# Scattering token rows into expert order during attention, with expert tiles loaded by plain transfers

## The chip, the cores and the metric

One NeuronCore of a Trainium2 chip runs the whole program. The metric is the device time in microseconds (µs) of one execution. The engines are TensorE (PE, matrix products; PEld are its weight loads), VectorE (DVE), ScalarE (ACT), GpSimd (POOL) and SyncE (SP); each runs its own list of instructions in the order in which it is written, and they hand work to each other by semaphores. SP, ACT and POOL also issue DMA transfers. Only POOL issues indirect ones here, which gather or scatter rows by a list of row numbers.

## What is computed

One transformer block on 16 sequences of 64 tokens (1,024 tokens of width 256), in float32. First layer norm and cross attention with 16 heads over a compressed context, added to the input; then layer norm and a mixture of experts, added again:

```python
x = x + xattn(layernorm(x), ctx_512, Wq, w_kc_q, w_kc_kv, W_qr, W_kr, Wo)
h = layernorm(x)
scores = softmax(h @ router_w.T + expert_bias)        # 16 experts
top_w, top_idx = top_k(scores, 4); top_w /= sum(top_w)
out[k] = (silu(h @ gate_proj[k]) * (h @ up_proj[k])) @ down_proj[k]   # 256 -> 224 -> 256
x = x + sum(out[top_idx] * top_w)
```

The kernel computes an expert only for the tokens that chose it: 4,096 pairs of token and expert, sorted by expert and cut into tiles of 128 rows. Each expert's last tile is partly empty. With these inputs 39 tiles are used.

## The kernel before

**Attention.** The 1,024 tokens are 8 tiles of 128, two sequences (b = 0 and 1) in each. A software pipeline handles in `step(i)` the scores and softmax of tile i, the output projection and second layer norm of tile i−1, and the router of tile i−2. On PE a step is: `score(i)`, `route(i-2)` (transposes of the normalized rows), half of `project(i-1)`, `logits(i-2)`, the other half, `ranks(i-2)` and `invert(i-3)`, then `transposed(i, 0)`, `query(i+1, 0, ·)`, `transposed(i, 1)`, `query(i+1, 1, ·)`, `attend(i)`. `transposed(i, b)` (L985) needs DVE's `norm(i, b)` (a reciprocal, L598, and a product, L600); `attend(i)` (L1002) needs ACT's copy `pt(i, b)` of both transposes. On DVE a step is: `rank(i-3)`, two maxima, `router(i-2)` (L636 and following), `norm(i, 0)`, `residual(i-1)` (L613 to L619), `norm(i, 1)`, `norm2(i-1)`, `weights(i-2)`, `tally(i-2)`.

**Sorting.** The normalized rows and their 16 expert weights are stored in token order to `rows` in DRAM. For each pair the kernel computes a place in expert order; PE turns the places into an inverse list (`invert`, with one-hot matrices made by DVE's `rank_rows`). After attention a table says which expert each tile belongs to, and `SLOT` holds for each tile the 128 token numbers.

**Experts.** Tiles are numbered g. Every engine runs `steps`, one entry per tile, written for four tiles (`UN = 4`) and repeated by a loop; from the second repetition on, each entry stands inside an `If` on the number of tiles used. For step k the order on each engine is:

- POOL: `gather(k+3)` (L320: an indirect DMA from `rows` into one of four buffers `XG`), then `add(k-2)` (L329: an indirect DMA that adds the 128 finished rows to `out` for even tiles, to a second array `odd` for odd ones; a wait makes it follow the landing of the add two tiles earlier).
- PE: `turn(k+1)` (L1125: transposes of the rows), `gate_up(k)` (L1136), `turn_act(k-1)` (L1149), `down(k-2)` (L1160).
- ACT: `rows_t(k+1)`, `index(k+1)` (L493: copies the token numbers that POOL needs into one of four buffers `IDX`), `silu(k)` (L513), `act_t(k-1)`.
- DVE: `weight(k+1)` (L820), `product(k)` (L829), `weigh(k-2)` (L839: scales the output rows and signals `scaled`).

`index(k+1)` carries in its second column the numbers for `add(k-1)`. It may overwrite its buffer once the add that read the old contents has landed; that is the add of tile k−5, by `n = nth_add(q, k - UN - BEHIND)`, called with k+1, where `nth_add(q, j)` is the semaphore's value after the add of tile j of its parity.

**End.** When the last add has landed, one DMA issued by POOL (L350) adds `odd` to `out` in DRAM.

Of the kernel before, what the change touches and what calls it, by code (L numbers as in the profile page):

```python
# [16 lines left out]
P = 128  # L17
# [10 lines left out]
XR = D + E  # L28
NT = (B * S * TOPK - E) // P + E
UN = 4  # L30
AHEAD = 3
BEHIND = 2
NG = -(-(NT + 1) // UN)
# [4 lines left out]
    int(v) for v in np.cumsum([0, P, DC, DC, 2, P, T, E * E, 1, P]))  # L38


def build(nc, x, ctxd, const, wqrp, wkrb, kcqT_a, kcqp_b, wq, kckv, woT, rwT, bias, wgu, wd, out):
    with ExitStack() as es:
# [17 lines left out]
        IOTAP = CN[:, C_IOTA:C_IOTA + P]  # L60
        STEP = CN[:, C_STEP:C_STEP + T]
# [37 lines left out]
        XE = sb("XE", [P, XR])  # L99
        XN2 = XE[:, 0:D]  # L100
# [15 lines left out]
        IOTAH = sb("IOTAH", [P, P], F16)  # L116
# [4 lines left out]
        RK4 = sb("RK4", [P, TOPK])  # L121
        RI4 = sb("RI4", [P, TOPK], I32)
        J4 = sb("J4", [P, TOPK], I32)
        S4I = sb("S4I", [P, TOPK], I32)
        S4F = sb("S4F", [P, TOPK])
        EJ4 = sb("EJ4", [P, TOPK])
        TOK = sb("TOK", [P, 1])
        OHS = sb("OHS", [P, TOPK, P], F16)
        VEJ = sb("VEJ", [P, TOPK, P], F16)
# [8 lines left out]
        INVT = WORK[:, 0:P]  # L138
        OHC = WORK[:, P:2 * P]
        OHCT = WORK[:, 2 * P:3 * P]  # L140
        INVZ = sb("INVZ", [P, NT])

        SLOT = sb("SLOT", [P, NG * UN + AHEAD + BEHIND, 2], U32)
        IDX = sb("IDX", [P, UN, 2], U32)
# [4 lines left out]
        ZERO = sb("ZERO", [P, D])  # L149
        WGU = sb("WGU", [P, E, IC, 2 * F])  # L150
# [25 lines left out]
        ej_done, tok_done, rk_read = sem("ej_done"), sem("tok_done"), sem("rk_read")  # L176
# [3 lines left out]
        ohs_done, inv_done, tb, tab_done, tab_ready = sem("ohs_done"), sem("inv_done"), sem("table_step"), sem("tab_done"), sem("tab_ready")  # L180
        slots_ready, row_stored, weight_stored = sem("slots_ready"), sem("row_stored"), sem("weight_stored")
# [6 lines left out]
        y_done, wc_done, spread = sem("y_done"), sem("wc_done"), sem("spread_step")  # L188

        rows = nc.dram_tensor("rows", (B * S, XR), F32, kind="Internal").ap()  # L190
# [16 lines left out]

        def experts(engine, g, n, least=0, most=E - 1):
# [10 lines left out]
        def positive(n):  # L219
            return not isinstance(n, int) or n > 0  # L220

# [3 lines left out]
        def _(sp):  # L225
# [24 lines left out]
            def store(t):  # L250
                if not no_tile(t):

                    sp.wait_ge(x1_done, t + 1)
                    sp.dma_start(out[bass.ts(t, P), :], X[:, bass.ds(t, 1), :].rearrange("p a i -> p (a i)")).then_inc(x1_stored, 16)

                    sp.wait_ge(l2_done, t + 1)
                    sp.dma_start(rows[bass.ts(t, P), 0:D], XE[:, 0:D]).then_inc(row_stored, 16)
                if not no_tile(t - 1):
                    sp.wait_ge(wt_done, t)
                    sp.dma_start(rows[bass.ts(t - 1, P), D:XR], XE[:, D:XR]).then_inc(weight_stored, 16)  # L260

            store(0)
            with sp.Fori(1, T) as t:
                store(t)
            store(T)

        @block.gpsimd
        def _(gp):
            gp.memset(ZERO[:, :], 0.0).then_inc(setup, 1)
            gp.memset(MH[:, :], -0.5).then_inc(setup, 1)  # L270
            gp.memset(CB[:, :, :, :], 0.0).then_inc(cb_zero, 1)

# [21 lines left out]
            for t in range(T):  # L294
                rstd2(t)

            gp.wait_ge(row_stored, 16 * T)
            gp.wait_ge(weight_stored, 16 * T)
# [3 lines left out]
            gp.wait_ge(tab_ready, 2)  # L302
            used = tiles_used(mybir.EngineType.Pool)
            gp.wait_ge(slots_ready, 1)
# [8 lines left out]
            def gather(q, j, rows_of):  # L313
                k = j % UN
                g = UN * q + j
                if outside(g):
                    return

                met((xg_done, g - UN + 1), (wc_done, g - UN + 1), (idx_ready, g - AHEAD + 1))
                gp.indirect_dma_start(out=XG[:, k, :], out_offset=None, in_=rows,  # L320
                                      in_offset=bass.IndirectOffsetOnAxis(ap=rows_of, axis=0)).then_inc(gathered[k], 16)

            def add(q, j, rows_of):
                g = UN * q + j
                if outside(g):
                    return
# [7 lines left out]
            for j in range(AHEAD):  # L334
                gather(0, j, SLOT[:, j, 0:1])

            def steps(q, ks):
                for k in ks:
                    gather(q, k + AHEAD, IDX[:, k, 0:1])
                    add(q, k - BEHIND, IDX[:, k, 1:2])  # L340


            def tail(q, k):

                for j in (k, k + 1):
                    met((idx_ready, UN * q + j + 1))
                    add(q, j - BEHIND, IDX[:, j % UN, 1:2])

                met(*((added[j % 2], nth_add(q, j - BEHIND)) for j in (k, k + 1)))
# [899 lines left out]
```

## Time and profile before

| | µs |
|---|---|
| median of 3 runs (307.4 to 309.49) | 309.48 |
| the profiled execution | 305.76 |
| its span, first to last instruction | 304.0 |
| PE busy | 247.0 (81%) |
| DVE busy | 132.3 (44%) |
| ACT busy | 126.7 (42%) |
| POOL busy | 116.1 (38%) |
| mean granted TensorE clock | 0.933 |

The span falls into the preparation (to about 29 µs), the attention steps (to 127), the passage from attention to experts (to 155), the experts (to 291) and the final sum (to 304). All times are from one profiled execution; the start of the span is zero. "Landing" is the time from the start of a DMA's issue to the arrival of its last byte. The granted clock is a share of TensorE's full speed; of its two levels 1.00 is 2.4 GHz and 0.50 is 1.2 GHz. A bracket behind a row gives the engine's idle time just before it and what ended it; "issue" means that the profile shows no release.

### The profile page before, as it was taken

The page shows a single profiled execution, that of the slowest core. Times are in us where ns is not written, and L with a number is a line of the kernel's source. Part 1 is how long each engine was busy: PE and PEld are TensorE (multiplying, and loading weights), DVE is VectorE, ACT ScalarE, POOL GpSimd, SP SyncE. Part 2 cuts the span into 40 slices and gives each one's busy share as a digit, 9 for nine tenths or more (in the row PEclk, how much of TensorE's full clock was granted, in tenths as well). Part 3 has the DMA queues.
Part 4 walks back from the last instruction along what each step waited for, and adds up shares of the span by engine and source line. Part 5 has one row for each costly group of instructions (what it writes and reads, how often), then busy time and mean ns, then how long its engine had stood idle before and what let it go on. Part 6 is the DMA issues. An engine that isn't in the chain of part 4 may idle for free.

```text
span 304.0 us, 7421 instructions
## 1 busy us (share of the span) xinstructions
PE 247.0 (81%) x2051; PEld 175.3 (58%) x2052; DVE 132.3 (44%) x505; ACT 126.7 (42%) x513; POOL 116.1 (38%) x101
## 2 busy tenths in 40 slices
PE   8686989999999999672589799989899999998200
PEld 6575777878878887261346455555555555555100
DVE  0652425397787887748613233223223323323100
ACT  1543558768769668300034233233333333333000
POOL 1240000000000000000064687787777777887610
PEclk9999999999999999677589999999999999999855
DMA  7999999920010110100022533544443453455452
GB/s 270 384 415 451 455 347 248 300 69 19 19 39 2 39 36 3 36 7 29 2 75 46 97 64 60 90 79 65 73 78 63 77 89 63 72 92 71 63 91 60
DMA packets 15591, 35.23 MB, mean 116 GB/s; under 512 B 4256, under 2 KB 11424, under 8 KB 14944
## 3 DMA queue, kind: packets, MB, share of 16 engines
q0 software_dynamic: 7776, 11.10, 21.8%
q1 hardware_dynamic: 6928, 21.33, 19.6%
q10 hardware_dynamic: 864, 2.50, 2.2%
q8 instruction: 14, 0.23, 0.3%
q14 instruction: 9, 0.07, 0.1%
HBM read 27.51 MB, written 9.37 MB: 121 GB/s over the span
## 4 chain that ended last, share of the span: by engine, by line
PE 55%; DMA 21%; DVE 12%; issue 5%; ACT 1%; POOL 1%; SPq 1%; POOLq 0%; DVEq 0%
PE bank L1136 14%; DMA XN<-rows,IDX 13%; PE bank L957 9%; PE bank L1160 7%; PE bank L1014 5%; DMA STAGE<-wq 5%; PE bank L1002 3%; PE bank L1125 3%; PE bank L985 3%; PE bank L975 2%; DVE WORK L600 2%; PE bank L1149 2%; DVE WORK L839 1%; PE bank L901 1%; DMA out<-WORK,IDX 1%
## 5 line engine op out<-in xcount | busy, mean ns | idle before, releaser
L1136 PE MATMUL bank<-WGU,XN 128*128 x156 | 67.8, 557 | 0.0
L292 POOL TENSOR_TENSOR RSTD<-VE,MH 128x1 f32<-128x1 f32 x8 | 4.3, 542 | 112.8 <-DVE VE L619 112.8
L320 POOL DMA_INDIRECT XN<-rows,IDX x39 | 38.5, 988 | 13.5 <-issue 7.3
L1160 PE MATMUL bank<-STAGE,CA 112*128 x156 | 40.0, 379 | 0.0
L429 ACT ACTIVATE WORK<-bank,NM 128x64 f32<-128x64 f32 x128 | 38.0, 328 | 2.2 <-DVE NM L590 2.1
L1136 PEld LDWEIGHTS bank<-WGU,XN 128*128 128x128 f32 x156 | 26.4, 189 | 17.4 <-issue 14.6
L329 POOL DMA_INDIRECT out<-WORK,IDX x20 | 31.8, 1590 | 11.1 <-issue 5.3
L829 DVE TENSOR_TENSOR WORK<-WORK,bank 128x224 f32<-128x224 f32 x39 | 15.1, 387 | 45.6 <-ACT WORK L513 45.6
L1014 PE MATMUL bank<-N,WORK 128*128 128x256 f32 x128 | 33.7, 410 | 0.3 <-ACT WORK L365 0.3
L329 POOL DMA_INDIRECT odd<-WORK,IDX x19 | 30.1, 1586 | 8.5 <-issue 8.5
L957 PE MATMUL bank<-XNT,M 128*128 128x128 f32 x256 | 31.1, 275 | 2.6 <-issue 2.6
L365 ACT ACTIVATE XN<-bank 128x256 f32<-128x256 f32 x40 | 15.3, 383 | 42.0 <-PE bank L1125 42.0
L513 ACT ACTIVATE WORK<-bank 128x224 f32<-128x224 f32 x39 | 13.9, 357 | 43.2 <-PE bank L1136 43.2
L957 PEld LDWEIGHTS bank<-XNT,M 128*128 128x128 f32 x256 | 29.8, 192 | 2.7 <-issue 2.7
L429 ACT ACTIVATION_READ_ACCUMULATOR WORK<-bank,NM 128x1 f32 x128 | 28.4, 222 | 0.0
L1160 PEld LDWEIGHTS bank<-STAGE,CA 112*128 112x128 f32 x156 | 26.5, 190 | 2.3 <-issue 0.2
L1014 PEld LDWEIGHTS bank<-N,WORK 128*128 128x128 f32 x128 | 24.6, 202 | 4.5 <-ACT WORK L365 0.6
L839 DVE TENSOR_SCALAR WORK<-bank,WC 128x256 f32<-128x256 f32 x39 | 18.9, 483 | 14.8 <-PE bank L1160 14.2
L1125 PE MATMUL bank<-CN,XN 128*128 128x128 f32 x80 | 16.8, 292 | 9.9 <-DMA XN<-rows,IDX 7.8
L1125 PEld LDWEIGHTS bank<-CN,XN 128*128 128x128 f32 x80 | 8.9, 141 | 22.1 <-DMA XN<-rows,IDX 18.1
L365 ACT ACTIVATE WORK<-bank 128x512 f32<-128x512 f32 x32 | 18.5, 604 | 7.5 <-PE bank L1002 5.3
L820 DVE COPY WC<-XN 128x1 f32 x40 | 6.1, 153 | 32.9 <-DVE WORK L839 22.8
(134 smaller groups left out, 331.9 us busy)
## 6 DMA issues: line engine op xcount, KB each, us to landing
WGU<-wgu SPq DMA_DIRECT2D x1, 7168.0 KB, 33.8
STAGE<-wd SPq DMA_DIRECT2D x1, 3584.0 KB, 21.5
STAGE<-wq SPq DMA_DIRECT2D x4, 512.0 KB, 15.3
STAGE<-woT SPq DMA_DIRECT2D x2, 1024.0 KB, 20.4
WORK<-kcqT_a SPq DMA_DIRECT2D x2, 512.0 KB, 9.1
X<-x ACTq DMA_DIRECT2D x2, 512.0 KB, 8.8
odd<-ZERO SPq DMA_DIRECT2D x1, 1024.0 KB, 23.9
out<-X SPq DMA_DIRECT2D x8, 128.0 KB, 1.7
```

Source lines behind the costliest of these rows:

```text
L320: gp.indirect_dma_start(out=XG[:, k, :], out_offset=None, in_=rows, in_offset=bass.IndirectOffsetOnAxis(ap=rows_of, axis=0)).then_inc(gath ...
L329: gp.indirect_dma_start(out=out if j % 2 == 0 else odd, out_offset=bass.IndirectOffsetOnAxis(ap=rows_of, axis=0), in_=YW[:, j % UN, :], in ...
L365: return act.activation(dst, src, ACT.Copy)
L429: act.activation(PR[:, b, to, :], bank[2 + b][:, q * L:(q + 1) * L], ACT.Exp, bias=NM[:, b, q:q + 1], accum_out=SM[:, b, to:to + 1]).then_ ...
L513: act.activation(SG[:, j % 2, :], bank[2 + j % 2][:, 0:F], ACT.Silu).then_inc(silu_done, 1)
L829: dve.tensor_tensor(AC[:, j % 2, :], SG[:, j % 2, :], bank[2 + j % 2][:, F:2 * F], ALU.mult).then_inc(act_done, 1)
L839: dve.tensor_scalar(YW[:, j % UN, :], bank[6 + j % 2][:, 0:D], WC[:, j % UN:j % UN + 1], None, ALU.mult).then_inc(scaled, 1)
L957: last = pe.matmul(bank[g][:, q * P:(q + 1) * P], M[:, c, h:h + 2, :].rearrange("p h d -> p (h d)"), XNT[:, c, bass.ts(t, P)], start=(c == ...
L1014: m = pe.matmul(bank[6][:, 0:D], CT[:, q, :], N[:, q, :], start=(q == 0), stop=(q == NP - 1))
L1125: last = pe.transpose(bank[j % 2][:, c * P:(c + 1) * P], XG[:, j % UN, c * P:(c + 1) * P], IDN)
L1136: last = pe.matmul(bank[2 + j % 2][:, 0:2 * F], XGT[:, j % 2, c, :], WGU[:, bass.ds(e, 1), c, :].rearrange("p a f -> p (a f)"), start=(c = ...
L1160: last = pe.matmul(bank[6 + j % 2][:, 0:D], ACT_T[:, j % 2, c, :], WD[:, bass.ds(e, 1), c, :].rearrange("p a f -> p (a f)"), start=(c == 0 ...
```

## The change

- **Places.** The running count of each expert starts at `e * CAP`, so that a pair's rank is at once its row in a larger array `rows` in expert order. The inverse list (`rank_split`, `rank_rows`, `invert`, the one-hot tiles and their three matrix products at the end) is gone.
- **Scatter.** A row now has 273 numbers: 256 values, 16 weights, the token number. For each token tile POOL issues four indirect DMAs (`place`) that write its rows to their four places. `place(t-1)` stands behind `rstd2(t)` in POOL's list. `XE` has three buffers.
- **Padding.** Behind the last row of each expert 128 rows of padding are written, whose token number is out of bounds: 8 transfers from SP, 8 from ACT.
- **Expert tiles.** SP loads them with plain DMAs (`load`) up to four ahead. POOL keeps only the adds. The token numbers now arrive in `XG`, and ACT's `index(j)` copies them out of there.
- **Loops.** The repetitions that are certain to be full run without `If`.
- **Final sum.** `out` and `odd` are loaded into SBUF in four pieces by ACT and SP, added by DVE, and stored.
- **Attention order.** PE issues `query(i+1, b)` ahead of `transposed(i, b)`, `ranks` behind the transposes, and in the first step behind attention the logits ahead of the projection. DVE does `residual(i-1)`, `norm(i, 0)`, `router(i-2)`, `norm(i, 1)`. ACT does `top` behind both `exp`, and `queries` ahead of `pt(i, 0)`. Router results move to other PSUM banks, and the wait for the router's weights moves from the first query to the first logits.

The diff, cut to its core:

```diff
 def place(t):                                       # POOL, new
+    gp.wait_ge(l2_done, t + 1)
+    gp.wait_ge(wt_done, t + 1)
+    gp.wait_ge(place_done, t + 1)
+    for k in range(TOPK):
+        gp.indirect_dma_start(out=rows, out_offset=bass.IndirectOffsetOnAxis(ap=PLACE[:, t % XB, k:k + 1], axis=0),
+                              in_=XE[:, t % XB, :], in_offset=None).then_inc(sent[t % XB], 16)
-for t in range(T):
+for t in range(T + 1):
     rstd2(t)
+    place(t - 1)

-def add(q, j, rows_of):                             # POOL
+def add(q, j):
-    met((scaled, g + 1), (added[j % 2], nth_add(q, j - 2)))
+    met((scaled, g + 1), (idx_ready, g + 1), (added[j % 2], nth_add(q, j - 2)))
     gp.indirect_dma_start(out=out if j % 2 == 0 else odd,
-                          out_offset=bass.IndirectOffsetOnAxis(ap=rows_of, axis=0),
+                          out_offset=bass.IndirectOffsetOnAxis(ap=IDX[:, j % UN:j % UN + 1], axis=0),
 def steps(q, ks):
     for k in ks:
-        gather(q, k + AHEAD, IDX[:, k, 0:1])
-        add(q, k - BEHIND, IDX[:, k, 1:2])
+        add(q, k - BEHIND)

+def load(q, j, tile):                               # SP, new
+    if positive(g - UN + 1):
+        sp.wait_ge(xg_done, g - UN + 1)
+        sp.wait_ge(wc_done, g - UN + 1)
+        sp.wait_ge(idx_ready, g - UN + 1)
+    sp.dma_start(XG[:, k, :], tiles[bass.ds(tile, 1), :, :].rearrange("a p i -> (a p) i")).then_inc(gathered[k], 16)

-def index(q, k):                                    # ACT
-    g = UN * q + k
-    n = nth_add(q, k - UN - BEHIND)
+def index(q, j):
+    g = UN * q + j
+    act.wait_ge(gathered[j % UN], nth_gather(q, j))
+    n = nth_add(q, j - UN)
     if positive(n):
-        act.wait_ge(added[k % 2], n)
-    act.activation(IDX[:, k % UN, :], SLOT[:, bass.ds(g + AHEAD, 1), :].rearrange("p a i -> p (a i)"),
-                   ACT.Copy).then_inc(idx_ready, 1)
+        act.wait_ge(added[j % 2], n)
+    act.activation(IDX[:, j % UN:j % UN + 1], XG[:, j % UN, D + E:XR], ACT.Copy).then_inc(idx_ready, 1)
 def steps(q, ks):                                   # ACT, unchanged
     for k in ks:
         rows_t(q, k + 1)
         index(q, k + 1)
         silu(q, k)
         act_t(q, k - 1)

+act.wait_ge(acc_done[0], 1)                         # ACT, the end; SP does the same with odd and SUMB
+for c in range(CH):
+    act.dma_start(SUMA[:, c, :], chunk(out, c)).then_inc(part_in[0][c], 16)
+for c in range(1, CH, 2):
+    act.wait_ge(summed, c + 1)
+    act.dma_start(chunk(out, c), SUMA[:, c, :]).then_inc(merged, 16)

 def step(i, first=False):                           # DVE
-    rank(i - 3)
     maximum(i, 0)
     maximum(i, 1)
+    residual(i - 1)
+    norm(i, 0)
     router(i - 2)
-    norm(i, 0)
-    residual(i - 1)
     norm(i, 1)
     norm2(i - 1)
     weights(i - 2)
     tally(i - 2)

 # PE, in step(i)
-    ranks(i - 2)
-    invert(i - 3)
+    for q in range(4):
+        query(i + 1, 0, q)
     transposed(i, 0)
     for q in range(4):
-        query(i + 1, 0, q)
+        query(i + 1, 1, q)
     transposed(i, 1)
-    for q in range(4):
-        query(i + 1, 1, q)
+    if not no_tile(i - 1):
+        pe.wait_ge(x1_done, i)
+    ranks(i - 2)
     attend(i)

 pe.wait_ge(setup, 2)                                # PE, ahead of the first query
-pe.wait_ge(ld["router"], 32)
```

## Rows read from the trace of the kernel before

**Rows 1.** POOL in the experts, from its timeline: start, duration, engine, line, [idle before].
```profile
227.17 1.59 POOL L329 DMA_INDIRECT odd<-WORK,IDX  x1 [0.30 <-issue]
229.07 0.99 POOL L320 DMA_INDIRECT XN<-rows,IDX  x1 [0.30 <-issue]
```
**Rows 2.** PE in the experts, from the timeline: two tiles in a row without a wait.
```profile
160.05 1.67 PE L1136 MATMUL bank<-WGU,XN 128*128 x4
162.86 1.67 PE L1136 MATMUL bank<-WGU,XN 128*128 x4
```
**Rows 3.** The chain of waits: start, duration, what (PE's wait; two attends).
```profile
26.23 2.62 issue
...
90.35 1.02 PE bank L1002 x8
...
102.14 1.02 PE bank L1002 x8
```
**Rows 4.** Groups by line and shape: busy µs, mean ns of one, idle before.
```profile
L839 DVE TENSOR_SCALAR WORK<-bank,WC 128x256 f32<-128x256 f32 x39 | 18.9, 483 | 14.8 <-PE bank L1160 14.2 <-DMA odd<-WORK,IDX 0.6
...
L829 DVE TENSOR_TENSOR WORK<-WORK,bank 128x224 f32<-128x224 f32 x39 | 15.1, 387 | 45.6 <-ACT WORK L513 45.6
...
L513 ACT ACTIVATE WORK<-bank 128x224 f32<-128x224 f32 x39 | 13.9, 357 | 43.2 <-PE bank L1136 43.2
...
L493 ACT ACTIVATE IDX<-SLOT 128x2 uint32 x36 | 7.0, 195 | 0.0
```
**Rows 5.** Timeline around the first add: product of tile 2, scaling of tile 0, its add.
```profile
162.14 0.39 DVE L829 TENSOR_TENSOR WORK<-WORK,bank 128x224 f32<-128x224 f32 x1 [1.49 <-ACT WORK L513]
...
162.84 0.48 DVE L839 TENSOR_SCALAR WORK<-bank,WC 128x256 f32<-128x256 f32 x1 [0.31 <-PE bank L1160]
...
164.26 1.63 POOL L329 DMA_INDIRECT out<-WORK,IDX  x1 [3.42 <-DVE WC L820]
```
**Rows 6.** DMA issues by line: queue, count, KB each, median µs to landing.
```profile
out<-X SPq DMA_DIRECT2D x8, 128.0 KB, 1.7
...
XN<-rows,IDX POOLq DMA_INDIRECT x39, 2.9
```
**Rows 7.** The view of source line L329 (the adds): spread of the time to landing.
```profile
DMA to landing us min/median/max: 2.8/3.7/3.9
```
**Rows 8.** Timeline of the end: product of tile 38, the last add, the sum of both arrays.
```profile
280.60 0.39 DVE L829 TENSOR_TENSOR WORK<-WORK,bank 128x224 f32<-128x224 f32 x1 [1.78 <-ACT WORK L513]
...
287.40 1.55 POOL L329 DMA_INDIRECT out<-WORK,IDX  x1 [0.82 <-DMA out<-WORK,IDX]
291.66 0.93 POOL L350 DMA_DIRECT2D out<-odd  x1 [2.71 <-DMA out<-WORK,IDX]
```
**Rows 9.** Timeline of attention: residual, norms, router on DVE, projection and transposes on PE.
```profile
85.54 0.42 DVE L613 TENSOR_TENSOR X<-bank,X 128x256 f32<-128x256 f32 x1
...
86.88 0.19 DVE L598 RECIPROCAL RI<-SM 128x8 f32<-128x8 f32 x1
...
94.77 1.97 PE L1014 MATMUL bank<-N,WORK 128*128 128x256 f32 x8
94.96 0.17 DVE L636 TENSOR_TENSOR LG<-bank,BI 128x16 f32<-128x16 f32 x1 [1.26 <-PE bank L1039]
...
96.50 0.19 DVE L598 RECIPROCAL RI<-SM 128x8 f32<-128x8 f32 x1
...
97.47 0.66 PE L985 MATMUL bank<-CN,WORK 128*128 128x128 f32 x4 [0.39 <-DVE WORK L600]
```
**Rows 10.** Timeline of the last attention step: attend of tile 7 behind ACT's copy.
```profile
125.03 1.98 PE L1002 MATMUL bank<-WORK,KR 64*64 64x512 f32 x8 [0.69 <-ACT WORK L365]
```
**Rows 11.** Timeline of the passage: last ranks on DVE, first transposes of expert rows.
```profile
143.18 0.22 DVE L697 TENSOR_REDUCE RK<-OR 128x4 f32<-128x64 f32 x1
...
154.93 0.41 PE L1125 MATMUL bank<-CN,XN 128*128 128x128 f32 x2 [0.74 <-DMA XN<-rows,SLOT]
```

More of the change, by code:

```diff
@@ L206, in outside, with row_tiles, ends, pad @@
             return isinstance(g, int) and g < 0
+        def row_tiles(engine, g, n):
+            _, e = nc.values_load_multi_w_load_instructions(
+                TABR[0:1, bass.ds(g, n)], engines=(engine,), min_val=0, max_val=ROWS // P,
+                skip_runtime_bounds_check_because="the table is made of minima with the number of tiles of rows")
+            return list(e)
+        def ends(engine, e, n):
+            _, r = nc.values_load_multi_w_load_instructions(
+                CNT[0:1, e:e + n], engines=(engine,), min_val=0, max_val=ROWS - P,
+                skip_runtime_bounds_check_because="an expert has at most as many rows as there are tokens")
+            return list(r)
+        def pad(engine, first, n):
+            engine.wait_ge(cnt_done, 1)
+            engine.wait_ge(setup, 4)
+            for r in ends(engine.engine, first, n):
+                engine.dma_start(rows[bass.ds(r, P), :], PADR[:, :]).then_inc(padded, 16)
         def experts(engine, g, n, least=0, most=E - 1):
@@ L262, in _ @@
[L262 to L265, printed above, removed]
+            sp.wait_ge(setup, 4)
+            sp.dma_start(rows[ROWS:ROWS + P, :], PADR[:, :]).then_inc(spare, 16)
+            for t in range(T):
+                sp.wait_ge(x1_done, t + 1)
+                sp.dma_start(out[t * P:(t + 1) * P, :], X[:, t, :]).then_inc(x1_stored, 16)
+            pad(sp, 0, E // 2)
+            for k in range(XB):
+                sp.wait_ge(sent[k], 16 * TOPK * len(range(k, T, XB)))
@@ new lines, in steps @@
+            def steps(q, ks):
+                for k, tile in zip(ks, row_tiles(mybir.EngineType.SP, UN * q + ks[0] + 1, len(ks))):
+                    load(q, k + 1, tile)
+            load(0, 0, row_tiles(mybir.EngineType.SP, 0, 1)[0])
+            steps(0, range(UN))
+            with sp.Fori(1, SURE) as q:
+                steps(q, range(UN))
+            with sp.Fori(SURE, NG) as q:
+                for k in range(UN):
+                    with sp.If(used > UN * q + k):
+                        steps(q, (k,))
@@ L267, in _ @@
+            sp.wait_ge(acc_done[1], 1)
+            for c in range(CH):
+                sp.dma_start(SUMB[:, c, :], chunk(odd, c)).then_inc(part_in[1][c], 16)
+            for c in range(0, CH, 2):
+                sp.wait_ge(summed, c + 1)
+                sp.dma_start(chunk(out, c), SUMA[:, c, :]).then_inc(merged, 16)
+            sp.wait_ge(merged, 16 * CH)
         @block.gpsimd
@@ L536, in tail @@
                 act_t(q, k - 1)
-                index(q, k + 1)
             steps(0, range(UN))
-            with act.Fori(1, NG) as q:
+            with act.Fori(1, SURE) as q:
+                steps(q, range(UN))
+            with act.Fori(SURE, NG) as q:
                 for k in range(UN):
@@ L717, in rank @@
-            def rank(t):
-                if no_tile(t):
-                    return
-                rank_split(t)
-                for k in range(TOPK):
-                    rank_rows(t, k)
-                dve.wait_ge(ohs_done, 8 * t + 8)
-                dve.tensor_scalar(TOK[:, :], TOK[:, :], float(P), None, ALU.add).then_inc(tok_done, 1)
+                dve.wait_ge(rk, 2 * t + 2)
+                if t >= XB:
+                    dve.wait_ge(sent[t % XB], 16 * TOPK * (t // XB))
+                with nc.allow_low_precision(reason="a sum of one whole number and of zeros is exact"):
+                    dve.tensor_reduce(PLACE[:, t % XB, :], OR[:, :, :], AX.X, ALU.add).then_inc(place_done, 1)
@@ L857, in _ @@
             steps(0, range(UN))
-            with dve.Fori(1, NG) as q:
+            with dve.Fori(1, SURE) as q:
+                steps(q, range(UN))
+            with dve.Fori(SURE, NG) as q:
                 for k in range(UN):
@@ L1184, in _ @@
             steps(0, range(UN), skip=BEHIND)
-            with pe.Fori(1, NG) as q:
+            with pe.Fori(1, SURE) as q:
+                steps(q, range(UN))
+            with pe.Fori(SURE, NG) as q:
                 for k in range(UN):
```

274 lines of the change are left out of this document (108 added, 166 removed).

## The prediction

> **What bounds the kernel now.** I read the chain of waits first, then the timelines of the stages, then the groups by line. Attention runs at one step per 11.79 µs (the two attends, 102.14 − 90.35) [rows 3], and PE works nearly all of it; in the rows shown it waits 0.39 µs for a norm [rows 9]. The experts are bound elsewhere. Between the products of tile 2 and of tile 38, 118.46 µs pass for 36 tiles [rows 5, 8], 3.29 each. POOL's entry there is an add of 1.59, a gather of 0.99 and 0.30 ahead of each: 3.18 [rows 1]. Where PE doesn't wait for a gather, it needs 162.86 − 160.05 = 2.81 [rows 2]. So POOL's issuing is the limit and PE is 0.4 behind it.
>
> **The experts after the change.** The gather leaves POOL: 1.89 per tile remain there, and PE's 2.81 would be next. But one wait is shortened. ACT's index(k+1) used to wait for the landing of the add of tile k−5. It now waits for that of tile k−3, and it stands ahead of silu(k) in ACT's list. What is queued behind it: silu(k), for that product(k) on DVE, and behind product(k) in DVE's list weigh(k−2), for that the add of tile k−2. The add of k−3 was itself issued only after weigh(k−3), which stands behind product(k−1). So the path from product(k−1) to product(k) holds a complete add, and no two adds overlap any more. The path, term by term:
>
> - product 0.39 and weigh 0.48 [rows 4];
> - from weigh's end (162.84 + 0.48 = 163.32) to the start of the add POOL takes 0.94 when it stood waiting [rows 5];
> - landing 3.7 from the start of the issue, of which 1.6 is POOL's issuing [rows 5, 7];
> - index 0.20 and silu 0.36 [rows 4].
>
> That is 6.07. Handovers between engines add about 0.1 and the overlap of neighbouring instructions on DVE and ACT takes back as much or a little more (estimates). I take 6.0. With the smallest landing, 2.8, it is 5.1; with the largest, 3.9, and no overlap 6.35 [rows 7]. PE's 2.81, POOL's 1.89 and SP's loads fit in beside it, and product(k−1) does not wait for anything later. The first tile that waits is 3 (index(4) waits for the add of tile 0), so the cycle counts from product(2) to product(38), 36 times: 216.0 in place of 118.5, **+97.5** (bounds 36 × 5.1 = 184, +65, and 36 × 6.35 = 229, +110).
>
> The Trainium skill, "DMA: Bandwidth & Descriptors", section "Anatomy of one DMA — SWDGE (gpsimd) path", gives 2.0 µs plus bytes over 436,000 for such a transfer, 2.3 for 128 KB; with it in place of 3.7 the cycle would be 4.7 (an estimate) and the experts' 36 tiles 168. The trace's own 3.7 is used: it contains the issue, and all adds lie between 2.8 and 3.9 [rows 7].
>
> **Attention.** Four scatters per step cost POOL 4 × (0.99 to 1.59, plus 0.30), 5.2 to 7.6 µs; a scatter without an accumulation is nearest to the gather [rows 1]. POOL has one small operation besides, and the cover is the step of 11.8; it would be gone below 8. Behind them in POOL's list stands rstd2 of the next tile, which is due only behind norm(i, 1). The ranking that DVE loses was hidden, and PE's invert was short. What costs is DVE's new order. The projection ends at 94.77 + 1.97 = 96.74. From there residual (86.88 − 85.54 = 1.34), a norm up to the transposes (97.47 − 96.50 = 0.97), the router (96.50 − 94.96 = 1.54), which ran in DVE's idle time before the projection's end, and the second norm (0.97) now follow one another [rows 9]: transposed(i, 1) can start at 101.56. Its 0.66 [rows 9] end at 102.22. Then ACT copies, and since the query that used to lie between is now ahead, attend waits 0.69 for it, as in the last step [rows 10]: 102.91 against 102.14 [rows 3], +0.8 a step, seven steps +5.4. PE's wait of 2.62 at the start, for the router's weights, goes [rows 3]: −2.6. Together **+2.8**. Were PE still the limit, the norm's wait of 0.39 and as much for invert (an estimate) would go in each step: −2.6 − 5.5 = −8.
>
> **The passage.** From the last rank (143.18 + 0.22) to the first transposes of expert rows 11.5 µs pass [rows 11]. After: POOL's 0.94 [rows 5], three spacings of 1.29 to 1.89 [rows 1], the last scatter's landing of 2.9 (as a gather) to 3.7 (as an add) [rows 6, 7], SP's register loads, about 1 (an estimate from POOL's 0.94), and a plain load, as the plain store 1.7 [rows 6]: 10.4 to 13.0. Nearest to the gather, but scatters of tile 6 may still be issuing: **+0.5**. Tables and padding run beside it.
>
> **The end.** Before, the add of `odd` begins at 291.66, and the span ends 12.3 later [rows 8]. Two arrays loaded in pieces, added and stored are at least a load, an add and a store (1.7 twice [rows 6], plus about 0.5), at most about the same 12.3 again with what ends the program. I take **0**, with ±4.
>
> **The sum** goes against the profiled execution's own 305.76 (span 304.0 and 1.8 around it): 305.76 + 97.5 + 2.8 + 0.5 = 406.6. The median of the runs lies 3.7 above that execution; I add 1.4 of it and predict **408**.
>
> **The rivals.** *A, the wait doesn't bind (not slower).* If each add had landed before index asks for it, PE's 2.81 would be the limit: 36 × 2.81 = 101.2, −17.3, and 305.8 − 17.3 + 2.8 + 0.5 + 1.4 = 293. For it: an isolated load no longer shares POOL's queue. Against: without the landing the path is 2.3, so the landing would have to be 0.5 or less, and its minimum is 2.8 [rows 7]. 4 in 100.
>
> *B, the landing shrinks.* With gathers out of the queue, the add could land in its minimum of 2.8: cycle 5.1, 305.8 + 65 + 2.8 + 0.5 + 1.4 = 376. Against: the last add, with no gather behind the previous ones, lands and lets the sum go only after 291.66 − 287.40 = 4.26 [rows 8], which with a reaction of up to 0.94 is 3.3 or more. The page's 2.3, above, is a stronger form. 10 in 100.
>
> *C, the clock falls in attention.* After PE's waits in the last step attend took 1.98 [rows 10], against 1.02 in the steps before [rows 3]: the lower of the two levels. The new step adds waits (for both norms and for the copy, about 0.5, 0.1 and 0.7 by the times above). If a third of seven steps ran at half speed, that is 7 × 3.9 = 27 more: 435. In the experts half speed would be 5.62 per tile, still under 6.0, and cost little. The Trainium skill, "TensorE: Matmul & The Clock Gate", Part 1, has the clock follow how busy the engine was, which speaks against a change that adds idle time; this trace agrees in the last step and shows nothing for the new order. 10 in 100.
>
> **Chances.** The forecast has 74, A 4, B 10, C 10, others 2. The forecast's own range is 393 to 424 (cycle 5.65 to 6.3, ±5 for the rest). 378 to 432 leaves out A, most of B, half of C and the others, 18 in 100. About 1% is what a measurement of this kernel can tell from no change: faster by more has 0.04 (A), within it 0.01, slower 0.95.
>
> **What would show it.** In the experts: products 6.0 apart with DVE waiting for silu; ACT idle ahead of index, released by an add's landing; POOL's adds 6.0 apart with idle time ahead; PE busy under half; loads from SP done long before use. In attention: steps of 12.6, DVE's router between the norms, PE waiting for the second norm and for ACT's copy. It is wrong if products stand under 5 apart, or if index finds its add landed.

## The result and the profile after

The changed kernel takes 408.87 µs (median of 4 runs, 407.96 to 409.72) against 308.44 of the kernel before on the same chip (median of 4 runs, 305.79 to 309.49): the ratio of after to before is 1.327, interval 1.317 to 1.337. Ratios and intervals, here and below, use only executions in the faster of two states, so they can differ a little from the quotient of the medians. The profiled execution has a span of 406.7 against 304.0, so 102.7 µs more. Cut at the same events in both traces:

| stretch | before | after | difference | predicted |
|---|---|---|---|---|
| start to attend of tile 7 | 125.03 | 128.85 | +3.8 | +2.8 |
| to the end of the last rank | 18.37 | 17.15 | −1.2 | 0 |
| to the first transposes of expert rows | 11.53 | 17.25 | +5.7 | +0.5 |
| to the product of tile 2 | 7.21 | 10.42 | +3.2 | 0 |
| product of tile 2 to that of tile 38 | 118.46 | 211.70 | +93.2 | +97.5 |
| to the end of the span | 23.40 | 21.33 | −2.1 | 0 |

The four stretches of after from the attend of tile 7 to the product of tile 38, by the view of windows. Columns: the stretch, its µs, busy µs (and instructions) of PE, PEld, DVE, ACT and POOL, the granted clock, DMA's busy share, GB/s.

```profile
128.85:146.00 17.15, 10.33 (x40) 6.59 (x40) 7.69 (x41) 2.34 (x8) 8.03 (x9) 0.70 0.17 64
146.00:163.25 17.25, 5.39 (x14) 3.56 (x15) 2.83 (x15) 0.11 (x1) 4.32 (x5) 0.60 0.70 180
163.25:173.67 10.42, 9.66 (x26) 5.26 (x27) 1.21 (x6) 4.44 (x14) 0.00 (x0) 0.64 0.31 83
173.67:385.37 211.70, 142.84 (x436) 79.85 (x434) 33.79 (x109) 37.04 (x145) 55.97 (x36) 0.82 0.25 40
```

Two of the same stretches of before:

```profile
154.93:162.14 7.21, 6.45 (x26) 3.80 (x27) 1.21 (x6) 4.25 (x13) 3.40 (x4) 1.00 0.37 96
162.14:280.60 118.46, 110.04 (x434) 65.31 (x433) 36.88 (x108) 40.26 (x145) 91.91 (x71) 1.00 0.45 73
```

In the experts' stretch POOL lost 36 µs of work, as the change means it to, and PE has as many instructions as before. Yet the stretch is 93 µs longer, and no engine is busy for more than 68% of it. PE's 142.84 are not more work either: the granted clock is 0.82, part of its products run at the lower of the two levels. Something is waited for. The groups by line of after say what (line, engine, operation, count, busy µs, mean ns; behind the second bar the idle time before them and what ended it):

```profile
L541 ACT ACTIVATE IDX<-XN 128x1 uint32<-128x1 f32 x40 | 8.1, 203 | 193.0 <-DMA odd<-WORK,IDX 87.0
L826 DVE TENSOR_TENSOR WORK<-WORK,bank 128x224 f32<-128x224 f32 x39 | 15.1, 387 | 169.3 <-ACT WORK L560 169.3
L382 POOL DMA_INDIRECT out<-WORK,IDX x20 | 31.1, 1557 | 103.5 <-DVE WORK L836 103.2
```

ACT stands 193 µs ahead of `index` (L541), DVE 169 ahead of `product` (L826) for ACT's `silu` (L560), POOL 104 ahead of its adds to `out` for DVE's `weigh` (L836). Before, `index` waited for no add, and `product` waited 45.6 in total [rows 4]. The view of waits (in total, times, longest) shows that `index` waits for landings of adds, 87.0 and 86.7 µs, in 36 tiles (the other 19.3 of the 193 are its one wait for the first load, ahead of the experts):

```profile
ACT IDX L541 <- DMA odd<-WORK,IDX: 87.0, 18, 5.0
ACT IDX L541 <- DMA out<-WORK,IDX: 86.7, 18, 5.7
```

One turn of this circle in the timeline of after (start, duration, engine, line, [idle before]):

```profile
245.13 0.39 DVE L826 TENSOR_TENSOR WORK<-WORK,bank 128x224 f32<-128x224 f32 x1 [4.89 <-ACT WORK L560]
...
245.44 0.48 DVE L836 TENSOR_SCALAR WORK<-bank,WC 128x256 f32<-128x256 f32 x1
...
246.75 1.55 POOL L382 DMA_INDIRECT out<-WORK,IDX  x1 [4.49 <-DVE WORK L836]
...
250.57 0.20 ACT L541 ACTIVATE IDX<-XN 128x1 uint32<-128x1 f32 x1 [4.92 <-DMA out<-WORK,IDX]
250.68 0.34 ACT L560 ACTIVATE WORK<-bank 128x224 f32<-128x224 f32 x1
...
251.05 0.39 DVE L826 TENSOR_TENSOR WORK<-WORK,bank 128x224 f32<-128x224 f32 x1 [4.76 <-ACT WORK L560]
```

Product and scaling take 0.79 to the end of the scaling, POOL starts the add 0.83 later, its landing releases `index` 3.82 after that, and `index` and `silu` take 0.48 to the next product: 5.92. Over the stretch the first turn takes 7.43 and the other 35 take 5.84 each.

### The profile page after: what moved, and what is told of

It is laid out like the page before. It is cut to its first block and busy times, and to the rows that moved or that the text cites. A ratio compares the mean times of both kernels' runs of the same rounds, so it can differ in the third digit from the quotient of the medians.

```text
span 406.7 us, 6926 instructions
## 1 busy us (share of the span) xinstructions
PE 282.9 (70%) x2018; PEld 193.1 (47%) x2019; DVE 113.2 (28%) x398; ACT 122.6 (30%) x512; POOL 104.7 (26%) x92
## 5 line engine op out<-in xcount | busy, mean ns | idle before, releaser
L1122 PE MATMUL bank<-WGU,XN 128*128 x156 | 85.5, 682 | 0.0
L541 ACT ACTIVATE IDX<-XN 128x1 uint32<-128x1 f32 x40 | 8.1, 203 | 193.0 <-DMA odd<-WORK,IDX 87.0
L826 DVE TENSOR_TENSOR WORK<-WORK,bank 128x224 f32<-128x224 f32 x39 | 15.1, 387 | 169.3 <-ACT WORK L560 169.3
L1135 PE MATMUL bank<-CN,WORK 128*112 128x128 f32 x78 | 19.6, 339 | 58.4 <-DVE WORK L826 58.3
L382 POOL DMA_INDIRECT out<-WORK,IDX x20 | 31.1, 1557 | 103.5 <-DVE WORK L836 103.2
L1135 PEld LDWEIGHTS bank<-CN,WORK 128*112 128x112 f32 x78 | 9.0, 155 | 90.0 <-DVE WORK L826 87.0
L1146 PE MATMUL bank<-STAGE,CA 112*128 x156 | 50.7, 459 | 0.0
L382 POOL DMA_INDIRECT odd<-WORK,IDX x19 | 29.5, 1552 | 77.3 <-DVE WORK L836 43.2
L1122 PEld LDWEIGHTS bank<-WGU,XN 128*128 128x128 f32 x156 | 34.3, 244 | 22.0 <-issue 21.3
L356 POOL DMA_INDIRECT rows<-XE,PLACE x32 | 31.5, 985 | 41.0 <-DVE PLACE L751 32.4
L1146 PEld LDWEIGHTS bank<-STAGE,CA 112*128 112x128 f32 x156 | 33.0, 234 | 3.9
L1111 PE MATMUL bank<-CN,XN 128*128 128x128 f32 x80 | 20.1, 341 | 21.0 <-issue 10.9
L1111 PEld LDWEIGHTS bank<-CN,XN 128*128 128x128 f32 x80 | 12.5, 174 | 31.8 <-issue 28.3
L836 DVE TENSOR_SCALAR WORK<-bank,WC 128x256 f32<-128x256 f32 x39 | 18.6, 478 | 3.4 <-PE bank L1146 3.4
## 6 DMA issues: line engine op xcount, KB each, us to landing
XN<-rows SPq DMA_DIRECT2D x40, 136.5 KB, 2.1
rows<-PADR SPq DMA_DIRECT2D x9, 136.5 KB, 6.3
rows<-PADR ACTq DMA_DIRECT2D x8, 136.5 KB, 6.1
```

The lines of the kernel that those rows point to most:

```text
L356: gp.indirect_dma_start(out=rows, out_offset=bass.IndirectOffsetOnAxis(ap=PLACE[:, t % XB, k:k + 1], axis=0), in_=XE[:, t % XB, :], in_off ...
L382: gp.indirect_dma_start(out=out if j % 2 == 0 else odd, out_offset=bass.IndirectOffsetOnAxis(ap=IDX[:, j % UN:j % UN + 1], axis=0), in_=YW ...
L826: dve.tensor_tensor(AC[:, j % 2, :], SG[:, j % 2, :], bank[2 + j % 2][:, F:2 * F], ALU.mult).then_inc(act_done, 1)
L836: dve.tensor_scalar(YW[:, j % UN, :], bank[6 + j % 2][:, 0:D], WC[:, j % UN:j % UN + 1], None, ALU.mult).then_inc(scaled, 1)
L1111: last = pe.transpose(bank[j % 2][:, c * P:(c + 1) * P], XG[:, j % UN, c * P:(c + 1) * P], IDN)
L1122: last = pe.matmul(bank[2 + j % 2][:, 0:2 * F], XGT[:, j % 2, c, :], WGU[:, bass.ds(e, 1), c, :].rearrange("p a f -> p (a f)"), start=(c = ...
```

## The experiments

Theory W: the wait in `index` for the add four tiles earlier, ahead of `silu` in ACT's list, sets the cycle. If it falls, the next limit is PE's 2.81 [rows 2]. The rivals: the landing itself, or its traffic beside SP's loads, is what slows the tiles, so that the place of the wait changes little; or POOL's wait between adds does it. The experiments undo the wait from four sides, and then the other parts of the change one by one. They were taken on three chips, and most kernels ran once; 13 runs of the kernel before lie between 302.1 and 311.18. So the smaller differences are read from stretches of the traces, and the totals of single runs are given for orientation.

### The one wait, put into the kernel before

The kernel before, with only the distance of its wait shortened; its gathers, its rows in token order and its attention stay.

```diff
-                n = nth_add(q, k - UN - BEHIND)
+                n = nth_add(q, k - UN)
```

> The kernel before with nothing of the change but the shorter wait: index(k+1) waits for the landing of the add of tile k-3 instead of k-5. POOL still issues gathers and adds, rows come in token order. Theory: the complete add comes onto the path as in the changed kernel, with a gather issued beside it: 5.9 to 6.2 per tile, 36 tiles in 212 to 223 in place of 118.5; total 400 to 415 us. Rival (plain loads, scatters or the new sums cost the time): unchanged, 306 to 310 us.

It takes 404.72 µs (one run; the kernel before on this chip 307.18, median of 13). Its waits and its 36 tiles, by the view of waits and that of windows:

```profile
ACT IDX L493 <- DMA out<-WORK,IDX: 91.5, 19, 5.2
ACT IDX L493 <- DMA odd<-WORK,IDX: 86.9, 18, 5.0
```

```profile
163.62:379.20 215.58, 144.51 (x436) 73.87 (x434) 33.80 (x108) 39.46 (x145) 92.86 (x72) 0.86 0.25 41
```

5.99 per tile, with the same two waits of 87 to 92 µs and nothing else of the change. The distance of this one wait, counted in tiles, is enough to cause the whole loss in the experts. Nothing about plain loads, scattered rows or their traffic is needed for it.

### The wait moved behind silu, in the changed kernel

```diff
                     rows_t(q, k + 1)
-                    index(q, k + 1)
                     silu(q, k)
                     act_t(q, k - 1)
+                    index(q, k + 1)
```

> The changed kernel with one line moved in ACT's list: in step k, index(k+1) stands behind silu(k) and act_t(k-1) instead of ahead of them. Theory (a complete add lies on the path from one product to the next, because silu(k) is queued behind the wait for the add of tile k-3): silu(k) is then behind the wait for the add of tile k-4, so the same path of 5.88 us plus about 0.3 for one more copy spans two tiles: products about 3.0 to 3.1 apart, 36 tiles in 108 to 112 in place of 211.7, total 305 to 310 us. Rival (the adds or PE are slow for another reason: plain loads contend with them, or PE's lower clock): the order of ACT's list changes nothing, 5.9 per tile and about 409 us.

`index` now stands behind `silu(k)` and `act_t(k−1)`. 315.66 µs (one run), 116.99 for the 36 tiles, 3.25 each: above the 108 to 112 and the 305 to 310 expected, and what makes the rest is not shown. `index` still waits for landings, but less, and `silu` of the same tile stands ahead of it:

```profile
ACT IDX L541 <- DMA out<-WORK,IDX: 41.1, 18, 3.2
ACT IDX L541 <- DMA odd<-WORK,IDX: 33.4, 18, 2.5
```

With four buffers and the same landing, the place of one instruction in ACT's list is worth 95 µs. The rival "the landing's traffic" would have left the time where it was.

### The wait made two tiles longer

`index` copies later, for tile k−1, and so waits for the add of tile k−5 (the second repetition is written out, so that the count waited for is a constant).

```diff
-                    index(q, k + 1)
                     silu(q, k)
                     act_t(q, k - 1)
+                    index(q, k - 1)
...
-            index(0, 0)
...
             steps(0, range(UN))
-            with act.Fori(1, SURE) as q:
+            steps(1, range(UN))
+            with act.Fori(2, SURE) as q:
```

> The changed kernel with index moved to where its number is due: in step k ACT does rows_t(k+1), silu(k), act_t(k-1), index(k-1), so that it waits for the add of tile k-5, as in the kernel before. Theory: the wait finds its add landed, PE sets the pace with 2.81 to 2.95 per tile, 36 tiles in 101 to 106 in place of 211.7; total 298 to 304 us, PE at the higher clock level in the experts. Rival (contention or the clock): about 409 us. Rival in between: some other wait of the new expert loop (loads from SP, POOL's adds) shows at 3.0 to 3.5 per tile, 305 to 325 us.

309.1 µs (median of 10 runs), a ratio to before of 1.013, interval 1.006 to 1.019. The expectation was 298 to 304 and missed. The 36 tiles take 3.02 each and not 2.81 to 2.95, by the windows, and the waits of this kernel show why:

```profile
176.06:284.90 108.84, 106.53 (x434) 65.81 (x433) 36.91 (x109) 39.86 (x145) 55.24 (x36) 1.00 0.47 80
```

```profile
PEld bank L1114 <- DMA XN<-rows: 9.0, 19, 1.0
...
SPq L295 <- ACT IDX L543: 76.8, 36, 7.6
```

PE's weight loads now wait 19 times for SP's loads, and SP's loads 36 times for `index`. A load may overwrite its buffer only when `index` has copied the token numbers out of it, and that copy was moved two tiles back: the wait went to another buffer, on a smaller scale (with eight buffers, below, SP waits for `index` only twice, 4.0 µs in total). The rest of the miss lies ahead of the experts, below.

### Eight buffers for the token numbers

`index` stays ahead of `silu`; only its buffers are doubled (8 × 4 bytes per partition), so that it waits for the add of tile k−7. ACT's and POOL's repetitions are written out, since the column is now g % (2 * UN) in both.

```diff
-        IDX = sb("IDX", [P, UN], U32)
+        IDX = sb("IDX", [P, 2 * UN], U32)
...
-                n = nth_add(q, j - UN)
+                n = nth_add(q, j - 2 * UN)
```

> The changed kernel with index where the change put it, ahead of silu, but eight buffers for the numbers in place of four, so that index(k+1) waits for the add of tile k-7; ACT's and POOL's expert loops are written out for that. Theory (the depth of the buffer is the cause, not the place in the list): the wait finds its add landed; and since XG is read out early, SP's loads are issued earlier than in e2_index_late, where PE waited for some of them at 3.02 per tile: 2.8 to 2.95 per tile, 36 tiles in 101 to 106. Rival (loads in the new place are late for another reason, such as SP's register loads): 3.0 per tile as in e2.

303.11 µs against 307.8 (one run each). The windows:

```profile
177.37:279.65 102.28, 102.28 (x434) 66.60 (x433) 36.88 (x108) 39.84 (x145) 55.10 (x36) 1.00 0.50 82
```

2.84 per tile (102.26 for the 36 tiles in a second kernel with eight buffers, below). PE is busy the whole stretch at the full clock, and among the waits none of `index` for an add is left. So this is the experts' part of the change as it was meant: 16.2 µs less than before (118.46 − 102.28), and the expert loop is at PE's limit.

### DVE's scaling ahead of the product

The circle is cut at another place: `weigh(k−2)` no longer stands behind `product(k)`.

```diff
                     weight(q, k + 1, e[k - ks[0]])
-                    product(q, k)
                     weigh(q, k - BEHIND)
+                    product(q, k)
```

> The changed kernel with two lines swapped in DVE's list: in step k, weigh(k-2) stands ahead of product(k). ACT's list is untouched. Theory: the add of k-2 no longer waits for product(k), but for down(k-2) on PE, which is behind turn_act(k-1) and so behind product(k-1). From product(k-1): turn_act 0.4, down 1.05, weigh 0.48, POOL 0.9, landing 3.7, index and silu 0.55, product 0.4 = 7.5 to 7.7, and this path leads to product(k+1), two tiles on: 3.75 to 3.9 per tile at PE's higher clock, up to 4.4 at the lower. 36 tiles in 135 to 158; total 332 to 356 us. Rival (contention or the clock): about 409 us. If only the place of index in ACT's list mattered, also about 409.

346.68 µs (one run), 149.77 for the 36 tiles, 4.16 each, within what was expected. The link from `product(k)` to `weigh(k−2)` behind it was one of the circle's. What remains, by the lists of the engines: product(k−1), then PE's turn_act(k−1) and down(k−2), weigh(k−2), its add, index(k+2), product(k+1). This closes over two tiles, 8.3 µs, and `weigh` now waits for `down`, as the waits of this kernel show:

```profile
DVE WORK L836 <- PE bank L1146: 62.0, 38, 3.1
ACT IDX L541 <- DMA out<-WORK,IDX: 61.6, 18, 4.5
```

None of the edits to the changed kernel so far touches what is transferred. POOL's own wait between adds was left as it was in all of them, too, and beside it the eight buffers run at 2.84 per tile: this rival falls as well.

### The order of residual and router on DVE

On top of the kernel with the longer wait: DVE's router back ahead of the first norm, as before the change; then PE's transposes back ahead of the queries, too.

```diff
-                residual(i - 1)
-                norm(i, 0)
                 router(i - 2)
+                norm(i, 0)
+                residual(i - 1)
                 norm(i, 1)
```

> The kernel of e2_index_late (index where its number is due) with DVE's attention order of the kernel before: router(i-2), norm(i,0), residual(i-1), norm(i,1); PE and ACT keep the new order. In e2 the attends are 12.54 us apart. Theory (DVE's row of residual, norm, router, norm behind the projection paces the step): the router goes back into DVE's idle time, the second transposes no longer wait for it, attends 11.7 to 12.0 apart (PE paces, with the gap of about 0.7 for ACT's copy left), attend of tile 7 four to six us earlier than e2's 130.35. Rival (the PE order alone costs the time, the copy of 0.7 ahead of attend and the scatters on POOL): attends stay at 12.4 or more.

```diff
+                transposed(i, 0)
                 for q in range(4):
                     query(i + 1, 0, q)
-                transposed(i, 0)
+                transposed(i, 1)
                 for q in range(4):
                     query(i + 1, 1, q)
-                transposed(i, 1)
```

> As e5_router_early, and PE issues transposed(i,b) ahead of query(i+1,b) again, as in the kernel before. Theory: the copy is covered by a query again, the norm's wait of about 0.4 is back; attends 11.3 to 11.6 apart (the 11.79 of before, less invert). Rival (putting the queries ahead is a gain by itself, as the words of the change have it): attends further apart than in e5_router_early.

The first takes 303.1 µs, the second 300.74 (one run each). In the steps without disturbance the attends stand 12.54 apart with the change's DVE order, 11.59 with the old one, 11.82 with the old order on both engines. So DVE's new order costs 0.95 a step, and PE's queries-first alone gives 0.23. Both expectations missed: 11.3 to 11.6 for the second, and for the first 11.7 to 12.0 and an attend of tile 7 four to six µs earlier (it came 9.3 earlier, 1.7 of that before the first attend). Yet the second total is the smaller by 2.4. The timelines of the last step (second transposes, attend, last projection) show where, first of the kernel with queries first:

```profile
119.55 0.79 PE L992 MATMUL bank<-CN,WORK 128*128 128x128 f32 x4 [1.52 <-DVE WORK L658]
...
121.03 1.98 PE L1005 MATMUL bank<-WORK,KR 64*64 64x512 f32 x8 [0.65 <-ACT WORK L412]
...
125.37 6.07 PE L1019 MATMUL bank<-N,WORK 128*128 128x256 f32 x16
```

and with transposes first:

```profile
121.38 0.66 PE L992 MATMUL bank<-CN,WORK 128*128 128x128 f32 x4 [1.51 <-DVE WORK L658]
...
122.72 1.09 PE L1005 MATMUL bank<-WORK,KR 64*64 64x512 f32 x8 [0.65 <-ACT WORK L412]
...
125.76 3.70 PE L1019 MATMUL bank<-N,WORK 128*128 128x256 f32 x16
```

In the first, both attend and the last projection ran at the lower clock level (1.98 for 1.09, 6.07 for 3.70), and from attend to the last rank it took 18.5 µs against 14.2. That the order of queries and transposes decides the level is not shown: in the last step no queries are left to issue, PE's pauses in it are nearly the same in both (0.83, 1.52 and 0.65 against 0.73, 1.51 and 0.65), and the kernel before, with its transposes first as well, ran this attend in 1.98 [rows 10].

### A quarter of the padding first

On top of the longer wait: SP writes the padding of experts 0 to 3, loads tiles 0 to 3, then writes the other twelve; ACT writes none.

```diff
-            pad(sp, 0, E // 2)
+            pad(sp, 0, UN)
...
-            sp.wait_ge(padded, 16 * E)
+            sp.wait_ge(padded, 16 * UN)
...
+            for j, tile in enumerate(row_tiles(mybir.EngineType.SP, 0, UN)):
+                load(0, j, tile)
+            for e in range(UN, E, UN):
+                pad(sp, e, UN)
+            sp.wait_ge(padded, 16 * E)
...
-            pad(act, E // 2, E // 2)
```

> The kernel of e2_index_late with the padding split: SP pads experts 0 to 3, loads tiles 0 to 3, and then pads experts 4 to 15, all from SP; it is waited for ahead of tile 4's load (tile g never belongs to an expert above g here, since every expert has rows). Theory (the passage is long because 16 padding transfers, 2.2 MB, and the last scatters keep the DMA engines busy to about 161, and the first load waits for all): from the last rank (147.7 in e2) to the first transposes of expert rows 18.6 us shrink to 12 to 14. Rival (the last scatters on POOL and SP's register loads make the passage): 17 to 19 as before. Cost to watch: tile 4's load may now be late, by up to 3 us.

From the last rank (145.83) to the first transposes 11.24 µs pass, against 18.6 in the same kernel without the edit (12 to 14 expected). SP's own rows in the timeline:

```profile
146.63 2.09 SPq L224 DMA_DIRECT2D rows<-PADR  x4
154.71 1.94 SPq L296 DMA_DIRECT2D XN<-rows  x4
157.23 7.35 SPq L224 DMA_DIRECT2D rows<-PADR  x12
167.78 0.35 SPq L296 DMA_DIRECT2D XN<-rows  x1
```

The total is 305.62 (one run): the load of tile 4 now waits until the twelve have landed and is issued only at 167.78, and the products of tiles 2 and 3 are 7.97 apart, for 3.08 without the edit: more than the 3 µs that the expectation allowed for.

### Repaired, without and with the padding and the last step

Eight buffers, DVE's old order, and half of `query(i+1, 1)` behind `transposed(i, 1)`, so that PE has work while ACT copies:

```diff
                 transposed(i, 0)
-                for q in range(4):
+                for q in range(2):
                     query(i + 1, 1, q)
                 transposed(i, 1)
+                for q in range(2, 4):
+                    query(i + 1, 1, q)
```

> Of these repairs only the eight buffers, DVE's old order and the last half of query(i+1,1) behind transposed(i,1). Theory: the copy of 0.65 ahead of attend is covered, attends 10.9 to 11.2 apart against 11.59 in e5_router_early; passage as there (about 19 us); 36 tiles in 102 to 104; total 292 to 297 us. Rival (ACT or DVE paces the step once PE's gaps are gone): attends 11.4 or more apart.

289.1 µs (one run, span 286.9), some 3 less than the least expected; the attends stand 10.89 apart. On top of that, the padding in four groups between SP's first loads, the table read before SP's waits, and products of zeros where PE would stand in the last step:

```diff
-            pad(sp, 0, E // 2)
+            pad(sp, 0, UN)
+            sp.wait_ge(tab_ready, 3)
...
+            first4 = row_tiles(mybir.EngineType.SP, 0, UN)
...
+            for j, tile in enumerate(first4):
+                load(0, j, tile)
+            pad(sp, UN, UN)
+            sp.wait_ge(padded, 16 * 2 * UN)
+            steps(0, (UN - 1,))
+            pad(sp, 2 * UN, UN)
...
-            pad(act, E // 2, E // 2)
...
+            def warm(i, n):
...
+                    for _ in range(n):
+                        pe.matmul(bank[0][:, 0:D], ZERO[:, 0:P], ZERO[:, :], start=True, stop=True)
```

> All repairs together: eight buffers for the token numbers, DVE's old attention order, PE with the queries ahead but the last half of query(i+1,1) behind transposed(i,1) so that it covers ACT's copy, padding split in four groups between SP's first loads (SP reads its table ahead of its waits), and a few products of zeros in PE's gaps of the last attention step and ahead of the last projection. Theory: attends 11.0 to 11.3 apart; the last projection at the higher clock level (about 3.8 us, not 5.4 to 6.1); last rank to first transposes of expert rows 10 to 12 us; 36 tiles in 102 to 106; total 282 to 290 us, 6 to 8% under the kernel before. Rival (the change's scheme cannot beat gathers): 298 us or more.

276.55 µs (median of 6 runs, 275.45 to 278.84) against 307.75 (median of 11): a ratio of 0.903, interval 0.897 to 0.908, and below the 282 to 290 expected, as the run without these two edits had been below its own. Two of its windows, attention and the 36 tiles:

```profile
40.11:115.78 75.67, 75.19 (x927) 65.75 (x926) 47.47 (x174) 60.46 (x283) 23.73 (x27) 1.00 0.40 131
...
149.87:253.28 103.41, 103.26 (x434) 66.34 (x433) 36.92 (x108) 39.95 (x145) 55.14 (x36) 1.00 0.54 91
```

PE is busy in all of attention and in all of the experts. Against the run without padding and zeros, span by span: last rank to first transposes 10.7 for 19.1 (−8.4, the padding), attend of tile 7 to the last rank 14.85 for 18.73 (−3.9, the stretch of the zeros: attend 1.09 for 1.98, last projection 3.70 for 6.28), the rest together −0.1. That is nearly all of the 12.4 between the two spans (286.9 − 274.5). That the zeros caused the −3.9 is likely but not shown: the kernel with the transposes first, above, ran the same two at 1.09 and 3.70 without any. With all of these repairs the changed kernel beats the kernel before by a tenth; with the eight buffers alone it was 303.11 for 307.8. Products of zeros in the last step do not depend on the change and were not tried in the kernel before, so not all of the tenth need belong to its idea.

## Why the prediction was right

**The experts, +97.5 predicted, +93.2 measured.** The mechanism is the one worked out: products 5.84 apart (6.0 predicted), DVE waiting for `silu`, ACT for an add's landing, POOL idle ahead of its adds. PE's busy share, in instructions unchanged, was predicted under half and is 67%: not more work, but the lower clock. The four terms from the timeline of one turn are 0.79 (0.87 predicted), 0.83 (0.94), 3.82 (3.7, without handover) and 0.48 (0.56): each engine's reaction a little shorter, the landing as before. (The bound of 6.35 for the cycle adds up to 6.37 by its own terms; nothing hangs on it.) The runs with eight buffers and with the shortened wait in the kernel before show this cause from both sides.

**Rival A** (the wait doesn't bind) fell in the first trace: `index` waits in 36 tiles. Its price was right, as the eight buffers show: 102.3 for 36 tiles, 101.2 in the sum.

**Rival B** (the landing shrinks) fell as well. The view of the adds' line (L382) of after:

```profile
DMA to landing us min/median/max: 2.9/3.7/4.8
```

The median is 3.7 as before [rows 7], although no gathers stand in the queue. The Trainium skill, "DMA: Bandwidth & Descriptors", section "Anatomy of one DMA — SWDGE (gpsimd) path", has 2.0 µs plus bytes over 436,000, 2.3 for 128 KB; this trace differs, and the measured 3.7 decided, of which 1.55 is POOL's issuing.

**Rival C** (the clock falls in attention) did not come: the granted clock is 0.99 between the first and the last attend, as before (43.87 to 125.03). The window of after:

```profile
41.20:128.85 87.65, 75.22 (x913) 64.11 (x913) 47.16 (x176) 59.48 (x283) 24.23 (x27) 0.99 0.35 108
```

It fell in the last step, as it had before [rows 10], and in the experts, where it is 0.82 and costs little, because PE is not the limit there. That much the prediction had allowed for. What it had not: between the first transposes and the product of tile 2 PE is the limit, and there the clock was 0.64 for 1.00 before (the windows above): +3.2. PE had stood for 9.28 µs just ahead of it, for 0.74 before [rows 11]; in the run with a quarter of the padding first it stood for 3.13, and the stretch took 8.23 at 0.79. So this cost, too, comes with the long passage, below.

**Attention, +2.8 predicted, +3.8 measured.** The attends stand 12.53 apart (12.56 predicted), by this order in the timeline of after:

```profile
97.29 0.42 DVE L668 TENSOR_TENSOR X<-bank,X 128x256 f32<-128x256 f32 x1 [2.96 <-PE bank L1016]
98.63 0.19 DVE L653 RECIPROCAL RI<-SM 128x8 f32<-128x8 f32 x1
99.47 0.17 DVE L694 TENSOR_TENSOR LG<-bank,BI 128x16 f32<-128x16 f32 x1
...
101.00 0.19 DVE L653 RECIPROCAL RI<-SM 128x8 f32<-128x8 f32 x1
101.97 0.42 PEld L989 LDWEIGHTS bank<-CN,WORK 128*128 128x128 f32 x4
...
103.32 1.09 PE L1002 MATMUL bank<-WORK,KR 64*64 64x512 f32 x8 [0.65 <-ACT WORK L412]
```

Residual, norm, router, norm one behind the other, then the transposes, ACT's copy and PE's wait of 0.65 for it (0.69 predicted). The run with DVE's old order has 11.59, so it is this order that sets the step. The start gained 2.67 (first attend at 41.20 for 43.87), 2.6 predicted: the wait is gone, but that the size fits so well is luck, since this attend lies between 40.77 and 42.69 in the six traces with the change's attention order, and at 43.87 and 45.31 in the two with the old one. The mis-sized term is the seven equal steps: the five in the middle cost 0.75 each, as forecast, but the first cost 0.93 (11.97 for 11.04) and the last 1.82 (12.99 for 11.17). Together that is 6.5 and not 5.4.

**The passage, +0.5 predicted, +5.7 measured: this step was wrong.** Its sentence was "Tables and padding run beside it." The timeline of after:

```profile
145.78 0.22 DVE L751 TENSOR_REDUCE PLACE<-OR 128x4 int32<-128x64 f32 x1
...
147.01 6.80 ACTq L224 DMA_DIRECT2D rows<-PADR  x8
147.03 6.70 SPq L224 DMA_DIRECT2D rows<-PADR  x8
...
150.71 0.96 POOL L356 DMA_INDIRECT rows<-XE,PLACE  x1 [0.30 <-issue]
161.01 2.89 SPq L296 DMA_DIRECT2D XN<-rows  x4
...
163.25 0.66 PE L1111 MATMUL bank<-CN,XN 128*128 128x128 f32 x2 [9.28 <-DMA XN<-rows]
```

The padding can't start before the last counts stand, SP's first load waits for all 16 of its transfers, and these 2.2 MB meet the last scatters. By the views of waits and of DMA issues of after in this stretch, and that of the scatters' line (L356) over the whole execution:

```profile
SPq L282 <- DMA rows<-PADR: 6.3, 1, 6.3
...
rows<-PADR ACTq DMA_DIRECT2D x8, 136.5 KB, 6.1
rows<-PADR SPq DMA_DIRECT2D x8, 136.5 KB, 5.6
...
rows<-XE,PLACE POOLq DMA_INDIRECT x5, 7.2
...
DMA to landing us min/median/max: 2.4/2.6/8.4
```

SP's last wait ahead of its loads, 6.3 µs, ended with a padding transfer, and scatters that land in 2.6 in the median took 7.2 here. The chain priced in the prediction fits what it held: with a quarter of the padding first, 11.24 remain, within its 10.4 to 13.0, though four padding transfers still lie in it. What was left out is that a wait for 16 transfers is part of the path, at their landing and not at their issue, and that the last scatters land later beside them.

**The end, 0 predicted with ±4, −2.1 measured**; not pursued.

**The sum.** +100.8 predicted on the span, +102.7 measured. The cycle was 4.3 too long, the passage and what follows it 8.4 too short, attention with its last ranks 0.2 too long, the end 2.1 too long: 408 came out that near because these cancel.

## What to carry to other kernels

When a buffer's contents move (here: who copies the token numbers, and when), count again how many tiles lie between the write and the release that it waits for, and put the whole circle together: every instruction ahead of which the waiting one stands in its engine's list, up to the DMA landing that ends it. A circle that closes over one tile costs its whole length per tile, whatever each engine's load is; one buffer of a few bytes more, or the wait behind the urgent instruction, is the repair (here 102.3 and 117.0 for the 36 tiles, from 211.7). The Trainium skill, "Perfetto Trace Analysis", section "Optimization Strategy", reads the same gap repeated on the engine that should be saturated as a possible lack of buffers; here that was so: PE's idle time, (211.70 − 142.84) / 36 = 1.9 in every tile, went with four more columns of one buffer.

## What the runs showed of the hardware

- Sixteen plain transfers of 136.5 KB into DRAM, issued by two queues within 6.8 µs, landed after about 6 µs each in the median; plain loads of the same size, one per tile in the experts, landed after 2.1. Scatters in their company took 7.2 in the median and up to 8.4; over the whole execution the median is 2.6.
- A scatter that does not accumulate keeps POOL busy for 0.96, one that adds for 1.55 to 1.61, in the changed kernel: about 0.6 of the 1.1 between their landings (2.6 and 3.7 in the median) lies in the issuing.
- The clock's level in the last attention step differed between two traces with nearly the same pauses of PE (above). Without products of zeros, attend of the last tile took 1.98 or 1.99 in ten traces and 1.09 in one; with them, in one trace, 1.09. The last projection took 5.30 to 6.28 in the traces of the changed kernels with the slower attend and 3.70 in the two with the faster one.
